# Tokenizer stage: query links two slots behind VectorE, variances finished in PSUM

## The chip, the cores and the metric

The kernel runs on one core of one Trainium2 chip. The metric is the device time in microseconds (us) of one execution. TensorE does the matmuls, VectorE, ScalarE and GpSimd the elementwise work, SyncE issues the DMAs. In the profile they are PE (with PEld for the weight loads), DVE, ACT, POOL and SP.

## The reference, cut to what matters

The reference is a chain of five layers over 64 images of 64 channels and 64x64 pixels. The change touches the first, the tokenizer. For every 4x4 patch it makes one token: the patch mean gives a query through a layer norm and a linear map, the 16 pixels give keys and values in the same way, a softmax over the 16 pixels in each of 8 heads weights the values, and the projected result is added to the patch mean.

```python
q = _ln(reduce_feats, ln_q_w, ln_q_b) @ Wq.T            # per patch
kv = _ln(unf, ln_kv_w, ln_kv_b) @ Wkv.T                 # per pixel
attn = softmax(einsum('bhpd,bhpnd->bhpn', q * scale, k), axis=-1)
aggre = einsum('bhpn,bhpnd->bhpd', attn, v)
return reduce_feats + aggre @ proj_w.T + proj_b
```

## The kernel before, in words

Two images lie side by side on the 128 partitions, so there are 32 pairs. Each pair has 4096 pixels, cut into 8 chunks of 512. The tokenizer is a software pipeline: one step per pair `n`, eight slots `j` in each step, and each engine has its own instruction list in the order that `step` writes out. Within a step, different stages belong to different pairs: the values of pair `n`, the softmax of `n + 1`, the keys of `n + 2` (one slot of them, by `SHIFT`, of `n + 1`), and the means, variances and query of pair `a = n + 3`.

In each slot TensorE makes a chunk of keys and of values from the pixels (`keys_and_values`); two PSUM banks each serve keys and values, so slot `j` waits until VectorE has used the banks of slot `j - 2`. VectorE multiplies the keys by the query (`key`) and the values by the softmax weights (`value`), GpSimd halves the products (`add_pixels`), and VectorE sums the rest (`reduce`). Between slots TensorE puts extra matmuls, in the order of its list: sums of pixels and squares with `var_sel` (`mean_mm`, `var_mm`), scores per head (`score_mm`), the query's centring, variance and linear map, and the output projection (`project`).

The query chain of pair `a` runs: GpSimd pools the pixels (`first_rows`, `pool_rest`) into `pooled`; TensorE centres it in slot 5; ScalarE squares (`query_square`); TensorE averages in slot 6; ScalarE takes the reciprocal root (`query_rstd`); VectorE multiplies (`query_norm`, at the end of its step); ScalarE applies gain and bias into `qa` (`query`); TensorE applies `tok_wq` in slot 7; ScalarE copies it to `qs`. VectorE also subtracts the squared mean from the mean square (`variance`) and adds `base` to the projection (`token`).

The softmax weights `share` go to DRAM and return spread over the rows of each head as `wide`, eight DMAs of 256 KB (`put_shares`, `spread_shares`); the next pair but three is loaded in two halves of 1 MB (`load`). All of these stand in one list on SyncE, and SyncE waits in that order.

Matmuls all carry line 254, because a helper issues them; they are told apart by their tiles.

Of the kernel before, what the change touches and what calls it, by code (L numbers as in the profile page):

```python
# [26 lines left out]
P = 128  # L27
# [50 lines left out]
def shape_constants():  # L78
# [3 lines left out]
    k.add("ident", eye)  # L82
    k.add("centre", twice(np.eye(C) - 1.0 / C))
# [111 lines left out]
SHIFT = 1  # L195


def tokenizer(nc, ctx, x, K, W, H, psum):
# [3 lines left out]
    HALF = PIX // 2  # L202

# [14 lines left out]
    qsq = sb("tok_qsq", TOK)  # L218
    qr = sb("tok_qr", TOK)
    qa, qn = qsq, qr  # L220
# [12 lines left out]
    z = sb("tok_z", TOK)  # L233
    wkc = sb("tok_wkc", P)
    wvc = sb("tok_wvc", P)
    wks, wvs = kq[:, 0:P], kq[:, P:2 * P]
    small = sb("tok_small", 4)
    lnq16, bv, pbz = small[:, 0:1], small[:, 1:2], small[:, 2:3]
# [4 lines left out]
    PROJ = QUERY  # L243
# [5 lines left out]
    names = ("prep_dve prep_pe prep_act prep2_pe prep2_act half quarter eighth pooled sq mean mean2 varq low0 var rstd qc qsq qv qr qn qa qq qs base "  # L249
# [33 lines left out]

    def keyed(n, s, j):

        return (n + 2, (s + 2) % NX, j - SHIFT) if j >= SHIFT else (n + 1, (s + 1) % NX, NCH + j - SHIFT)

# [3 lines left out]
    def _(sp):  # L291
# [24 lines left out]
        def step(n, i, s):  # L316
            more = there(n) and (not isinstance(n, int) or n + NX < NP)
            if more:
                sp.wait_ge(S["vx"], n * NCH + 4)
                load(s, 0, i * NX + (NX + s))  # L320
            if there(n + 1):
                put_shares(n + 1, (s + 1) % NX)
                for c in range(NCH):
# [8 lines left out]
    def _(pool):  # L332
        G = nc.gpsimd

        def first_rows(a, s, h):
# [4 lines left out]
            pool.wait_ge(S["pooled"], 2 * a + h)  # L340
            G.tensor_tensor(o, v[:, :, 0:2], v[:, :, 2:4], ALU.add).then_inc(S["half"], 1)  # L341

        def pool_rest(a, s, h):
# [3 lines left out]
            pool.wait_ge(S["half"], k)  # L347
            q = quarter[:, :].rearrange("p (h w) -> p h w", w=IMG)
            G.tensor_tensor(q, v[:, :, 0], v[:, :, 1], ALU.add).then_inc(S["quarter"], 1)
            pool.wait_ge(S["quarter"], k)  # L350
            q = quarter[:, :].rearrange("p (t j) -> p t j", j=4)
            e = eighth[:, :].rearrange("p (t j) -> p t j", j=2)
            G.tensor_tensor(e, q[:, :, 0:2], q[:, :, 2:4], ALU.add).then_inc(S["eighth"], 1)
            pool.wait_ge(S["eighth"], k)
            at = s * TOK + h * (TOK // 2)
            G.tensor_tensor(pooled[:, at:at + TOK // 2], e[:, :, 0], e[:, :, 1], ALU.add).then_inc(S["pooled"], 1)
# [16 lines left out]

        def step(n, i, s):
            a, sa = n + AHEAD, (s + AHEAD) % NX
            loads = 16 * (i + (s + AHEAD) // NX + 1)
            for j in range(NCH):
                if j == 0 and there(a):
                    pool.wait_ge(x_in[sa][0], loads)
                    pool.wait_ge(S["base"], past(a - 3))  # L380
                    pool.wait_ge(S["qc"], past(a - 3))
                    first_rows(a, sa, 0)
                if j == 1 and there(a):
                    pool_rest(a, sa, 0)
                if j == 2 and there(a):
                    pool.wait_ge(x_in[sa][1], loads)
                    first_rows(a, sa, 1)
                if j == 3 and there(n + 1):
                    weights_of(n + 1, (s + 1) % NX)
                if j == 4 and there(a):  # L390
                    pool_rest(a, sa, 1)
                if there(n):
                    add_pixels(n, j)

        steps(pool, step)

    @block.tensor
    def _(pe):

        pe.wait_ge(S["prep_dve"], 3)  # L400
        mm(ps[:, 0, 0:P], K("centre"), wks[:, :])
        mm(ps[:, 0, P:2 * P], K("centre"), wvs[:, :])
        mm(ps[:, 1, 0:1], W("tok_wv"), W("L0_tok_ln_kv_b")).then_inc(S["prep_pe"], 1)
        pe.wait_ge(S["prep_act"], 3)
# [3 lines left out]
        def mean_mm(a, s, h, loads):  # L408

            pe.wait_ge(x_in[s][h], loads)  # L410
            if h == 0:
                pe.wait_ge(S["mean2"], a)
            for g in range(4):
# [5 lines left out]
        def var_mm(a, h):  # L419

            pe.wait_ge(S["sq"], 4 * a + 2 * h + 2)
            if h == 0:
                pe.wait_ge(S["varq"], a)
            for g in range(4):
                last = mm(ps[32 * g:32 * g + 32, VAR, :], K("var_sel")[:, 32 * h:32 * h + 32], sq[:, g * CH:(g + 1) * CH],
                          start=(h == 0), stop=(h == 1))
            last.then_inc(S["var"], 1)

# [11 lines left out]
        def project(n):  # L440
            pe.wait_ge(S["zred"], n * NCH + NCH)
            pe.wait_ge(S["qs"], n + 4 if not isinstance(n, int) else min(n + 4, NP))
            mm(ps[:, PROJ, 0:TOK], W("tok_wp"), z[:, :]).then_inc(S["pj"], 1)

# [9 lines left out]
        def keys_and_values(n, s, j):  # L454

            m, ms, c = keyed(n, s, j)
            has_key, has_value = there(m), there(n)
            if has_key:
                pe.wait_ge(S["kq"], past(m * NCH + c - 1))
            if has_value:  # L460
                pe.wait_ge(S["zmul"], past(n * NCH + j - 1)).then_inc(S["free"], 1)
            for k in range(CH // (STRIDE * IMG)):
                if has_key:
                    for img in range(2):
                        last = quarter_mm(KEY[c % 2], wkc, ms, c, k, img, False)
# [8 lines left out]
        def step(n, i, s):  # L474
            a, sa = n + AHEAD, (s + AHEAD) % NX
            loads = 16 * (i + (s + AHEAD) // NX + 1)
            for j in range(NCH):
                keys_and_values(n, s, j)
                if j == 0 and there(a):
                    mean_mm(a, sa, 0, loads)  # L480
                if j == SHIFT and there(n + 1):
                    score_mm(n + 1, 1)
                if j == 2:
                    if there(n - 1):
                        project(n - 1)
                    if there(a):
                        var_mm(a, 0)
                if j == 3 and there(a):
                    mean_mm(a, sa, 1, loads)
                if j == 5:  # L490
                    if there(n + 2):
                        score_mm(n + 2, 0)
                    if there(a):
                        pe.wait_ge(S["pooled"], 2 * a + 2)
                        pe.wait_ge(S["qs"], a)
                        if there(n - 1):
                            pe.wait_ge(S["tok"], n)
                        mm(ps[:, QUERY, 0:TOK], K("centre"), pooled[:, sa * TOK:(sa + 1) * TOK]).then_inc(S["qc"], 1)
                if j == 6 and there(a):
                    pe.wait_ge(S["qsq"], a + 1)  # L500
                    mm(ps[:, QUERY, TOK:2 * TOK], K("mean"), qsq[:, :]).then_inc(S["qv"], 1)
                    var_mm(a, 1)
                if j == 7 and there(a):
                    pe.wait_ge(S["qa"], a + 1)
                    mm(ps[:, QUERY, TOK:2 * TOK], W("tok_wq"), qa[:, :]).then_inc(S["qq"], 1)

        steps(pe, step)
        project(NP - 1)

    @block.scalar  # L510
    def _(act):
# [4 lines left out]
        A(bv, ps[:, 1, 0:1], ACT.Copy).then_inc(S["prep_act"], 1)  # L516
        act.wait_ge(S["prep2_pe"], 1)
        A(pbz, ps[:, 1, 1:2], ACT.Identity, bias=W("L0_tok_proj_b")).then_inc(S["prep2_act"], 1)
        act.wait_ge(S["prep2_act"], 1)
        act.wait_ge(S["prep_dve"], 3)  # L520
# [13 lines left out]
        def rstd_of(m, s):  # L534
            r = rstd[:, (s % 2) * CH:(s % 2 + 1) * CH]
            act.wait_ge(S["varq"], m + 1)
            A(r, r, ACT.Relu).then_inc(S["low0"], 1)
# [3 lines left out]
        def base_of(m, s):  # L541
            act.wait_ge(S["pooled"], 2 * m + 2)
            act.wait_ge(S["tok"], past(m - 1))
# [3 lines left out]
        def query_square(a):  # L547
            act.wait_ge(S["qc"], a + 1)
            act.wait_ge(S["qq"], a)
            A(qsq[:, :], ps[:, QUERY, 0:TOK], ACT.Square, scale=1.0 / PX).then_inc(S["qsq"], 1)  # L550

        def query_rstd(a):
            act.wait_ge(S["qv"], a + 1)
            act.wait_ge(S["qa"], a)
            A(qr[:, :], ps[:, QUERY, TOK:2 * TOK], ACT.Abs_reciprocal_sqrt, bias=K("eps")).then_inc(S["qr"], 1)
# [6 lines left out]
        def query(a, s):  # L562
            act.wait_ge(S["qn"], a + 1)
            A(qa[:, :], qn[:, :], ACT.Identity, bias=W("L0_tok_ln_q_b"), scale=lnq16).then_inc(S["qa"], 1)  # L564
            act.wait_ge(S["qq"], a + 1)
            act.wait_ge(S["kq"], past((a - 1) * NCH))
            A(qs[:, (s % 2) * TOK:(s % 2 + 1) * TOK], ps[:, QUERY, TOK:2 * TOK], ACT.Copy, scale=float(C) ** -0.5).then_inc(S["qs"], 1)

        def step(n, i, s):
            a, sa = n + AHEAD, (s + AHEAD) % NX  # L570
            loads = 16 * (i + (s + AHEAD) // NX + 1)
            if there(a):
                squares(a, sa, 0, loads)
            if there(n):
                base_of(n, s)
            if there(n + 1):
                exp_pair(n + 1)
            if there(a):
                squares(a, sa, 1, loads)
                mean_square(a)  # L580
                query_square(a)
                query_rstd(a)
            if there(n + 2):
                rstd_of(n + 2, (s + 2) % NX)
            if there(a):
                query(a, sa)

        steps(act, step)

    @block.vector  # L590
    def _(dve):
        V = nc.vector
        V.tensor_scalar(wks[:, :], W("tok_wk"), W("L0_tok_ln_kv_w"), None, ALU.mult).then_inc(S["prep_dve"], 1)
        V.tensor_scalar(wvs[:, :], W("tok_wv"), W("L0_tok_ln_kv_w"), None, ALU.mult).then_inc(S["prep_dve"], 1)
        V.tensor_scalar(lnq16, W("L0_tok_ln_q_w"), 1.0 / PX, None, ALU.mult).then_inc(S["prep_dve"], 1)

        def query_norm(a):
            dve.wait_ge(S["qr"], a + 1)
            V.tensor_tensor(qn[:, :], ps[:, QUERY, 0:TOK], qr[:, :], ALU.mult).then_inc(S["qn"], 1)

        def key(m, s, c):
            if c == 0:
                dve.wait_ge(S["qs"], m + 1)
                dve.wait_ge(S["scored"], past(2 * m - 1))
            if c == 4:
                dve.wait_ge(S["scored"], 2 * m)
# [5 lines left out]
        def reduce(n, c):  # L612
            k = c % 4
            dve.wait_ge(S["zadd"], n * NCH + c + 1)
            if c == 0:
                dve.wait_ge(S["pj"], n)
# [1441 lines left out]
```

## Time and profile before

| what | us |
|---|---|
| median of 3 runs | 2484.04 (2482.51 to 2487.41) |
| profiled execution, its own time | 2488.81 |
| its span, first to last instruction | 2486.7 |
| tokenizer stage, first to last instruction | about 0 to 819 |
| mean granted TensorE clock over the span | 0.919 |

Busy time in the profile is the sum of instruction spans; an idle time stands with the instruction after it and with what released that instruction. Consecutive VectorE instructions overlap by some 0.08 us, so the distance from start to start is the better cost of one. The page's slices are 62 us wide; the tokenizer fills the first thirteen.

### The profile page before, as it was taken

The page shows a single profiled execution, that of the slowest core. Times are in us where ns is not written, and L with a number is a line of the kernel's source. Part 1 is how long each engine was busy: PE and PEld are TensorE (multiplying, and loading weights), DVE is VectorE, ACT ScalarE, POOL GpSimd, SP SyncE. Part 2 cuts the span into 40 slices and gives each one's busy share as a digit, 9 for nine tenths or more (in the row PEclk, how much of TensorE's full clock was granted, in tenths as well). Part 3 has the DMA queues.
Part 4 walks back from the last instruction along what each step waited for, and adds up shares of the span by engine and source line. Part 5 has one row for each costly group of instructions (what it writes and reads, how often), then busy time and mean ns, then how long its engine had stood idle before and what let it go on. Part 6 is the DMA issues. An engine that isn't in the chain of part 4 may idle for free. (4 is left out here: it accounts for less than half of the span.)

```text
span 2486.7 us, 39176 instructions
## 1 busy us (share of the span) xinstructions
PE 2024.7 (81%) x12588; PEld 944.7 (38%) x12604; DVE 1736.4 (70%) x3816; ACT 1360.5 (55%) x2426; POOL 604.3 (24%) x631
## 2 busy tenths in 40 slices
PE   6777777877777788887777678777779999999997
PEld 2222222222223565655444445555522222223232
DVE  2777678777688555555799765675667877777776
ACT  4444444444443577776677656656535555555553
POOL 5666667767675000000000001101100000000000
PEclk9988899899899789989899979989779999999999
DMA  4656565666655100000000100000000000000000
GB/s 186 185 170 186 175 183 175 186 191 186 194 164 141 25 1 0 0 0 0 1 0 0 26 1 1 0 0 0 1 0 5 5 8 4 8 8 4 8 5 13
DMA packets 72599, 152.20 MB, mean 61 GB/s; under 512 B 25168, under 2 KB 27216, under 8 KB 64080
## 3 DMA queue, kind: packets, MB, share of 16 engines
q1 hardware_dynamic: 72528, 151.30, 20.5%
q8 instruction: 39, 0.64, 0.1%
q14 instruction: 32, 0.26, 0.0%
HBM read 138.69 MB, written 12.58 MB: 61 GB/s over the span
## 5 line engine op out<-in xcount | busy, mean ns | idle before, releaser
L1860 DVE SCALAR_TENSOR_TENSOR mo_hid<-psum,mo_nb,mo_gbs 128x1024 f32<-128x1024 f32 x256 | 328.2, 1282 | 138.9 <-ACT mo_gbs L1729 98.2
L1729 ACT ACTIVATE mo_gbs<-psum 128x1024 f32<-128x1024 f32 x256 | 261.0, 1020 | 226.7 <-PE psum L1632 226.7
L254 PE MATMUL psum<-tok_x,tok_wkc 64*64 64x256 f32 x2048 | 303.8, 421 | 19.5 <-DVE tok_zp L623 18.8
L609 DVE TENSOR_TENSOR tok_kq<-psum,tok_qs 128x512 f32<-128x512 f32 x256 | 175.7, 686 | 194.6 <-PE psum L254 194.2
L254 PE MATMUL psum<-tok_x,tok_wvc 64*64 64x256 f32 x2048 | 303.4, 421 | 5.6 <-DVE tok_zp L623 5.6
L1647 PE MATMUL psum<-mo_hid,mo_w2c 128*64 128x512 f32 x1024 | 276.6, 618 | 7.5 <-DVE mo_hid L1860 5.3
L1641 PE MATMUL psum<-mo_hs,mo_stage 64*128 64x512 f32 x1024 | 264.1, 594 | 0.3 <-DVE mo_dsel L1915 0.3
L1381 POOL TENSOR_TENSOR ho_mr<-ho_vps,ho_tab 128x256 f32<-128x256 f32 x32 | 23.2, 726 | 927.0 <-ACT ho_vps L1330 926.9
L364 POOL TENSOR_TENSOR tok_zh<-tok_zp 128x256 f32<-128x256 f32 x256 | 194.2, 760 | 222.4 <-DVE tok_zp L623 222.4
L254 PEld LDWEIGHTS psum<-tok_x,tok_wkc 64*64 64x64 f32 x2048 | 134.8, 143 | 242.5 <-issue 209.0
L623 DVE TENSOR_TENSOR tok_zp<-psum,tok_wide 128x512 f32<-128x512 f32 x256 | 174.1, 680 | 2.6 <-DMA tok_wide<-tok_shared 2.4
L1787 POOL TENSOR_TENSOR mo_ya<-mo_ya,weights_sb 128x512 f32<-128x512 f32 x16 | 20.5, 1284 | 638.6 <-DVE mo_ya L1875 638.6
L341 POOL TENSOR_TENSOR tok_half<-tok_x 128x1024 f32<-128x1024 f32 x64 | 152.6, 2385 | 29.2 <-DMA tok_x<-x 28.0
L254 PEld LDWEIGHTS psum<-tok_x,tok_wvc 64*64 64x64 f32 x2048 | 133.0, 143 | 12.8 <-issue 10.8
L528 ACT ACTIVATE tok_sq<-tok_x 128x1024 f32<-128x1024 f32 x128 | 127.5, 1045 | 7.7 <-PE psum L254 4.7
L1647 PEld LDWEIGHTS psum<-mo_hid,mo_w2c 128*64 128x64 f32 x1024 | 50.7, 135 | 199.8 <-DVE mo_hid L1860 145.6
L532 ACT ACTIVATE tok_score<-tok_score 128x512 f32<-128x512 f32 x32 | 20.2, 630 | 176.6 <-DVE tok_score L645 176.6
L1632 PE MATMUL psum<-mo_gts,mo_sel 48*128 48x512 bf16 x512 | 100.3, 388 | 10.3 <-ACT mo_gbs L1729 7.4
L617 DVE TENSOR_REDUCE tok_z<-tok_zh 128x32 f32<-128x256 f32 x256 | 104.4, 409 | 0.5 <-POOL tok_zh L364 0.5
L1641 PEld LDWEIGHTS psum<-mo_hs,mo_stage 64*128 64x128 f32 x1024 | 99.9, 193 | 7.2 <-DVE mo_dsel L1915 0.8
L254 PE MATMUL psum<-tok_qsq,weights_sb 128*128 128x256 f32 x64 | 31.8, 590 | 80.9 <-ACT tok_qsq L564 80.9
L1632 PEld LDWEIGHTS psum<-mo_gts,mo_sel 48*128 48x128 bf16 x512 | 24.6, 93 | 177.9 <-ACT mo_gbs L1729 136.8
(295 smaller groups left out, 4284.6 us busy)
## 6 DMA issues: line engine op xcount, KB each, us to landing
tok_x<-x SPq DMA_DIRECT2D x64, 1024.0 KB, 5.2
tok_wide<-tok_shared SPq DMA_DIRECT2D x256, 256.0 KB, 4.8
tok_shared<-tok_share SPq DMA_DIRECT2D x32, 256.0 KB, 2.0
out<-mo_yb SPq DMA_DIRECT2D x64, 64.0 KB, 1.6
weights_sb<-weights_in SPq DMA_DIRECT2D x1, 1789.0 KB, 8.7
consts_sb<-consts SPq DMA_DIRECT2D x1, 1042.0 KB, 4.9
mo_stage<-experts_up SPq DMA_DIRECT2D x2, 512.0 KB, 6.4
mo_wdown<-experts_down SPq DMA_DIRECT2D x1, 512.0 KB, 8.9
```

The source lines that it names most:

```text
L254: return nc.tensor.matmul(out, lhsT, rhs, start=start, stop=stop, **kw)
L341: G.tensor_tensor(o, v[:, :, 0:2], v[:, :, 2:4], ALU.add).then_inc(S["half"], 1)
L364: G.tensor_tensor(eighths(zh[:, k * (CH // 2):(k + 1) * (CH // 2)]), v[:, :, 0:PX // 2], v[:, :, PX // 2:PX], ALU.add)\
L528: A(sq[:, c * CH:(c + 2) * CH], xt[:, at:at + 2 * CH], ACT.Square).then_inc(S["sq"], 1)
L609: V.tensor_tensor(patches(kq[:, c * CH:(c + 1) * CH]), patches(ps[:, KEY[c % 2], :]), over_pixels(qs[:, at:at + CP], CP), ALU.mult).then_i ...
L617: V.tensor_reduce(z[:, c * CP:(c + 1) * CP], eighths(zh[:, k * (CH // 2):(k + 1) * (CH // 2)]), AX.X, ALU.add).then_inc(S["zred"], 1)
L623: V.tensor_tensor(zp[:, (c % 4) * CH:(c % 4 + 1) * CH], ps[:, VALUE[c % 2], :], wide[:, c * CH:(c + 1) * CH], ALU.mult).then_inc(S["zmul"], 1)
L1632: m = mm(ps[:, GB + img, :], sel[lo:lo + PARTS * NE, P * e:P * e + P], gts[s][lo:lo + PARTS * NE, :], start=True, stop=True)
L1641: m = mm(ps[:, HID + 2 * (e % 2) + img, :], stage[lo:lo + 64, FF * e:FF * e + FF], hs[s][lo:lo + 64, :], start=True, stop=True)
L1647: m = mm(ps[64 * img:64 * img + 64, Y, :], w2c[:, C * e:C * e + C], hid[e % 2][:, UT * img:UT * img + UT], start=False, stop=(e == NE - 1))
L1729: A(images(gbs[e % 2]), ps[:, GB:GB + 2, :], ACT.Copy).then_inc(S["gbs"], 1)
L1860: V.scalar_tensor_tensor(images(hid[e % 2]), ps[:, at:at + 2, :], nb1[:, e:e + 1], images(gbs[e % 2]), ALU.max, ALU.mult)\
```

## The change

VectorE loses three kinds of work. `variance` goes: TensorE adds minus the squared mean onto the variance bank with a matmul by a minus-identity (`minus_square`), and ScalarE reads the bank by patches in its `Relu`. `token` goes: TensorE adds `base` with an identity matmul in `project`, and ScalarE copies the sum to `tokens`. `query_norm` goes to GpSimd, on a copy `qc` that ScalarE takes out of PSUM.

The query chain is done in two halves of 128 tokens, and its matmuls stand in new slots: centring in 2 and 6, variance in 4 and in 0 of the next step, the linear map in 7 and in 3 of the next step. The gain is folded into the weights (`wqs`) and the bias into ScalarE's copy (`bq`). The projection moves from slot 2 to slot 4 and to the bank of the means, `mean_mm` from slots 0 and 3 to 5 and 6, `var_mm` from 2 and 6 to 3 and to 0 of the next step, `score_mm` of the first half from 5 to 7. `SHIFT` goes: all keys are of pair `n + 2`.

GpSimd's `first_rows` is split into two parts, the pooling of the first half of the next pair starts in slots 5 to 7, and `add_pixels` comes one slot later. VectorE's last two `reduce` of a pair move into the next step. On SyncE the last two of the eight spreads come after the load of the second half.

```diff
         def minus_square(a):
+            pe.wait_ge(S["mean2"], a + 1)
+            mm(ps[:, VAR, :], K("minus"), mean2[:, :], start=False, stop=True).then_inc(S["varq"], 1)
...
+        def query_linear(a, h):
+            pe.wait_ge(S["qn"], 2 * a + h + 1)
+            pe.wait_ge(S["qcs"], 2 * a + h + 2 if not isinstance(a, int) else min(2 * a + h + 2, 2 * NP))
+            mm(ps[:, QUERY, TOK + h * HT:TOK + (h + 1) * HT], wqs[:, :], qn[:, h * HT:(h + 1) * HT]).then_inc(S["qq"], 1)
...
             for j in range(NCH):
                 keys_and_values(n, s, j)
-                if j == 0 and there(a):
-                    mean_mm(a, sa, 0, loads)
-                if j == SHIFT and there(n + 1):
+                if j == 0 and there(a - 1):
+                    query_variance(a - 1, 1)
+                    var_mm(a - 1, 1)
+                    minus_square(a - 1)
+                if j == 1 and there(n + 1):
                     score_mm(n + 1, 1)
-                if j == 2:
-                    if there(n - 1):
-                        project(n - 1)
+                if j == 2 and there(a):
+                    query_centre(a, sa, 0)
+                if j == 3:
+                    if there(a - 1):
+                        query_linear(a - 1, 1)
                     if there(a):
                         var_mm(a, 0)
-                if j == 3 and there(a):
+                if j == 4:
+                    if there(a):
+                        query_variance(a, 0)
+                    if there(n - 1):
+                        project(n - 1, s - 1)
+                if j == 5 and there(a):
+                    mean_mm(a, sa, 0, loads)
+                if j == 6 and there(a):
+                    query_centre(a, sa, 1)
                     mean_mm(a, sa, 1, loads)
-                if j == 5:
+                if j == 7:
+                    if there(a):
+                        query_linear(a, 0)
                     if there(n + 2):
                         score_mm(n + 2, 0)
...
             for j in range(NCH):
-                m, ms, c = keyed(n, s, j)
-                if there(m):
-                    key(m, ms, c)
+                if there(n + 2):
+                    key(n + 2, s + 2, j)
+                if j == 2 and there(n + 1):
+                    shifted(n + 1)
+                if j == 4 and there(n + 1):
+                    shares(n + 1)
                 if there(n):
                     value(n, j)
-                    if j > 1:
-                        reduce(n, j - 2)
                 if j == 1 and there(n + 1):
-                    normed_scores(n + 1, (s + 1) % NX)
...
+                    normed_scores(n + 1, s + 1)
+                if j == 3 and there(n + 1):
+                    denominator(n + 1)
+                if j < 2:
                     if there(n - 1):
-                        token(n - 1, i, s - 1)
-                if j == 4 and there(n + 1):
-                    denominator(n + 1)
-                    shares(n + 1)
-            if there(a):
-                query_norm(a)
-            if there(n):
-                reduce(n, NCH - 2)
-            if there(a):
-                variance(a, sa)
-            if there(n):
-                reduce(n, NCH - 1)
+                        reduce(n - 1, s - 1, NCH - 2 + j)
+                elif there(n):
+                    reduce(n, s, j - 2)
...
+                if j == 0:
+                    if there(a):
+                        columns(a, sa, 0)
+                    if there(n - 1):
+                        add_pixels(n - 1, NCH - 1)
+                    if there(a - 1):
+                        query_norm(a - 1, 1)
                 if j == 1 and there(a):
+                    first_rows(a, sa, 1, loads, 0)
+                if j > 0 and there(n):
+                    add_pixels(n, j - 1)
+                if j == 1 and there(a):
+                    first_rows(a, sa, 1, loads, 1)
+                if j == 2 and there(n + 1):
                     weights_of(n + 1, (s + 1) % NX)
+                if j == 3 and there(a):
+                    second_rows(a, 1)
                 if j == 4 and there(a):
+                    columns(a, sa, 1)
+                    query_norm(a, 0)
...
+                for c in range(NCH - 2):
                     spread_shares(n + 1, (s + 1) % NX, c)
             if more:
                 sp.wait_ge(S["vx"], n * NCH + NCH)
                 load(s, 1, i * NX + (NX + s))
+            if there(n + 1):
+                for c in range(NCH - 2, NCH):
+                    spread_shares(n + 1, (s + 1) % NX, c)
```

## Rows read from the trace of the kernel before

**Rows 1.** The page: the span, and the busy share of PE in 40 slices.
```profile
span 2486.7 us, 39176 instructions
...
PE   6777777877777788887777678777779999999997
```

**Rows 2.** Timeline of VectorE: start, duration; first and last of 28 consecutive L641, one per pair.
```profile
94.58 0.69 DVE L641 TENSOR_REDUCE tok_top<-tok_score 128x32 f32<-128x512 f32 x1
...
759.15 0.69 DVE L641 TENSOR_REDUCE tok_top<-tok_score 128x32 f32<-128x512 f32 x1
```

**Rows 3.** Busy time by engine between these: PE, PEld, DVE, ACT, POOL, clock, DMA share.
```profile
94.58:759.15 664.57, 509.52 (x4969) 187.66 (x4970) 491.18 (x918) 296.18 (x405) 454.51 (x461) 0.90 0.61 181
```

**Rows 4.** Waits in the same stretch: engine, line, releaser; total us, times, longest.
```profile
DVE tok_kq L609 <- PE psum L254: 166.2, 112, 4.0
...
PE psum L254 <- ACT tok_qsq L564: 72.1, 27, 2.7
PE psum L254 <- POOL tok_pooled L356: 65.8, 27, 4.0
...
PE psum L254 <- DVE tok_zp L623: 14.2, 12, 1.6
```

**Rows 5.** Busy time in stretches of 2 us behind the end of one step; columns as Rows 3.
```profile
410.00:412.00 2.00, 0.00 (x0) 0.00 (x0) 2.00 (x6) 0.28 (x1) 0.90 (x2) 0.99 1.06 257
412.00:414.00 2.00, 1.63 (x6) 0.81 (x10) 0.99 (x4) 0.61 (x3) 2.00 (x1) 0.50 1.04 257
```

**Rows 6.** Timeline of TensorE's weight loads: the first load of each of six groups.
```profile
413.52 0.18 PEld L254 LDWEIGHTS psum<-tok_x,tok_wkc 64*64 64x64 f32 x2 [0.65 <-issue]
...
415.43 0.16 PEld L254 LDWEIGHTS psum<-tok_x,consts_sb 128*32 128x32 f32 x8 [0.76 <-issue]
...
417.45 0.16 PEld L254 LDWEIGHTS psum<-tok_kq,consts_sb 128*32 128x32 f32 x8 [0.39 <-issue]
418.45 0.14 PEld L254 LDWEIGHTS psum<-tok_x,tok_wkc 64*64 64x64 f32 x2 [0.84 <-issue]
...
419.47 0.30 PEld L254 LDWEIGHTS psum<-tok_z,weights_sb 128*128 128x128 f32 x2 [0.39 <-issue]
420.10 0.16 PEld L254 LDWEIGHTS psum<-tok_sq,consts_sb 128*32 128x32 f32 x8 [0.33 <-issue]
```

**Rows 7.** Timeline of VectorE: one key, value, reduce and the next key.
```profile
400.02 0.68 DVE L609 TENSOR_TENSOR tok_kq<-psum,tok_qs 128x512 f32<-128x512 f32 x1
400.62 0.68 DVE L623 TENSOR_TENSOR tok_zp<-psum,tok_wide 128x512 f32<-128x512 f32 x1
401.22 0.41 DVE L617 TENSOR_REDUCE tok_z<-tok_zh 128x32 f32<-128x256 f32 x1
401.54 0.68 DVE L609 TENSOR_TENSOR tok_kq<-psum,tok_qs 128x512 f32<-128x512 f32 x1
```

**Rows 8.** Groups in the stretch of Rows 3: count, busy us, mean ns, idle before.
```profile
L364 POOL TENSOR_TENSOR tok_zh<-tok_zp 128x256 f32<-128x256 f32 x217 | 165.2, 763 | 184.9 <-DVE tok_zp L623 184.9
...
L341 POOL TENSOR_TENSOR tok_half<-tok_x 128x1024 f32<-128x1024 f32 x54 | 128.8, 2385 | 13.4 <-DMA tok_x<-x 13.1
...
L349 POOL TENSOR_TENSOR tok_quarter<-tok_half 128x512 f32<-128x512 f32 x54 | 72.4, 1340 | 0.0
...
L356 POOL TENSOR_TENSOR tok_pooled<-tok_half 128x128 f32<-128x128 f32 x55 | 28.9, 526 | 4.3
```

**Rows 9.** The line L645 (`shifted`): shortest, median and longest in ns.
```profile
L645 DVE TENSOR_TENSOR tok_score<-tok_score,tok_top x32: 681/1006/2465, 53.6 to 797.5; 128x512 f32<-128x512 f32 x32
```

**Rows 10.** Timelines of VectorE and SyncE: share, the spreads, the second half's load.
```profile
404.32 0.69 DVE L658 TENSOR_TENSOR tok_share<-tok_attn,tok_rden 128x512 f32<-128x512 f32 x1 [0.20 <-DVE tok_rden L652]
...
407.49 5.01 SPq L309 DMA_DIRECT2D tok_wide<-tok_shared  x8
412.74 0.39 SPq L294 DMA_DIRECT2D tok_x<-x  x1
```

**Rows 11.** The load issued at 412.74: us from issue to landing.
```profile
DMA to landing us min/median/max: 7.9/7.9/7.9
```

More of the change, by code:

```diff
@@ L82, in shape_constants @@
     k.add("ident", eye)
+    k.add("minus", -eye)
     k.add("centre", twice(np.eye(C) - 1.0 / C))
@@ L248, in tokenizer @@
     shared = nc.dram_tensor("tok_shared", (2, P, CH), F32, kind="Internal").ap()
-    names = ("prep_dve prep_pe prep_act prep2_pe prep2_act half quarter eighth pooled sq mean mean2 varq low0 var rstd qc qsq qv qr qn qa qq qs base "
+    names = ("prep_dve prep_pe prep_act prep2_pe prep2_act half quarter eighth pooled sq mean mean2 varq low0 var rstd qc qcs qsq qv qr qn qq qs base "
              "kx kq scored s1 top shifted exp den rden er share vx zmul zadd zred pj tok free")
@@ L333, in _, with first_rows @@
         G = nc.gpsimd
-        def first_rows(a, s, h):
+        def first_rows(a, s, h, loads, part):
             at = s * PIX + h * HALF
@@ L339, in first_rows, with second_rows, columns @@
             o = half[:, :].rearrange("p (h i w) -> p h i w", i=2, w=IMG)
-            pool.wait_ge(S["pooled"], 2 * a + h)
+            n = HALF // (STRIDE * IMG) // 2
+            if part == 0:
+                pool.wait_ge(x_in[s][h], loads)
+                pool.wait_ge(S["pooled"], 2 * a + h)
+            v, o = v[:, part * n:(part + 1) * n], o[:, part * n:(part + 1) * n]
             G.tensor_tensor(o, v[:, :, 0:2], v[:, :, 2:4], ALU.add).then_inc(S["half"], 1)
-        def pool_rest(a, s, h):
+        def second_rows(a, h):
             k = 2 * a + h + 1
             v = half[:, :].rearrange("p (h i w) -> p h i w", i=2, w=IMG)
-            pool.wait_ge(S["half"], k)
             q = quarter[:, :].rearrange("p (h w) -> p h w", w=IMG)
+            pool.wait_ge(S["half"], 2 * k)
             G.tensor_tensor(q, v[:, :, 0], v[:, :, 1], ALU.add).then_inc(S["quarter"], 1)
-            pool.wait_ge(S["quarter"], k)
+        def columns(a, s, h):
+            k = 2 * a + h + 1
             q = quarter[:, :].rearrange("p (t j) -> p t j", j=4)
             e = eighth[:, :].rearrange("p (t j) -> p t j", j=2)
+            pool.wait_ge(S["quarter"], k)
             G.tensor_tensor(e, q[:, :, 0:2], q[:, :, 2:4], ALU.add).then_inc(S["eighth"], 1)
+            at = s * TOK + h * HT
             pool.wait_ge(S["eighth"], k)
-            at = s * TOK + h * (TOK // 2)
-            G.tensor_tensor(pooled[:, at:at + TOK // 2], e[:, :, 0], e[:, :, 1], ALU.add).then_inc(S["pooled"], 1)
+            pool.wait_ge(S["base"], past(a - 3))
+            pool.wait_ge(S["qc"], past(2 * a - 6))
+            G.tensor_tensor(pooled[:, at:at + HT], e[:, :, 0], e[:, :, 1], ALU.add).then_inc(S["pooled"], 1)
         def add_pixels(n, c):
@@ L377, in step @@
             for j in range(NCH):
-                if j == 0 and there(a):
[L379 to L382, printed above, removed]
-                if j == 1 and there(a):
[L384 to L387, printed above, removed]
@@ L389, in step @@
+                if j == 2 and there(n + 1):
                     weights_of(n + 1, (s + 1) % NX)
+                if j == 3 and there(a):
+                    second_rows(a, 1)
                 if j == 4 and there(a):
-                    pool_rest(a, sa, 1)
-                if there(n):
-                    add_pixels(n, j)
+                    columns(a, sa, 1)
+                    query_norm(a, 0)
+                if j == 5 and there(a + 1):
+                    first_rows(a + 1, s, 0, 16 * (i + 2), 0)
@@ L395, in _ @@
+                if j == 6 and there(a + 1):
+                    first_rows(a + 1, s, 0, 16 * (i + 2), 1)
+                if j == 7 and there(a + 1):
+                    second_rows(a + 1, 0)
+        for part in range(2):
+            first_rows(0, 0, 0, 16, part)
+        second_rows(0, 0)
         steps(pool, step)
+        add_pixels(NP - 1, NCH - 1)
     @block.tensor
     def _(pe):
-        pe.wait_ge(S["prep_dve"], 3)
+        pe.wait_ge(S["prep_dve"], 4)
         mm(ps[:, 0, 0:P], K("centre"), wks[:, :])
@@ L412, in mean_mm @@
                 pe.wait_ge(S["mean2"], a)
+                if there(a - 4):
+                    pe.wait_ge(S["tok"], a - 3)
             for g in range(4):
@@ L536, in rstd_of @@
             act.wait_ge(S["varq"], m + 1)
-            A(r, r, ACT.Relu).then_inc(S["low0"], 1)
+            act.wait_ge(S["er"], past(m - 1))
+            act.wait_ge(S["s1"], past(m - 1))
+            n = STRIDE * IMG
+            for k in range(CH // n):
+                at = (s % 2) * CH + k * n
+                v = rstd[:, at:at + n].rearrange("p (w i j) -> p w i j", i=STRIDE, w=SIDE, j=STRIDE)
+                last = A(v, by_patch(ps[:, VAR, :], k), ACT.Relu)
+            last.then_inc(S["low0"], 1)
             act.wait_ge(S["low0"], m + 1)
@@ L571, in step @@
             loads = 16 * (i + (s + AHEAD) // NX + 1)
+            if there(a - 1):
+                query_rstd(a - 1, 1)
+                rstd_of(a - 1, (sa - 1) % NX)
             if there(a):
                 squares(a, sa, 0, loads)
+                query_square(a, 0)
+            if there(n + 1):
+                exp_pair(n + 1)
+            if there(a - 1):
+                query_out(a - 1, (sa - 1) % NX, 1)
+            if there(n - 1):
+                token(n - 1, i, s - 1)
+            if there(a):
+                query_rstd(a, 0)
+            if there(a):
+                squares(a, sa, 1, loads)
+                query_square(a, 1)
+                mean_square(a)
             if there(n):
                 base_of(n, s)
-            if there(n + 1):
-                exp_pair(n + 1)
             if there(a):
[L579 to L584, printed above, removed]
-            if there(a):
-                query(a, sa)
+                query_out(a, sa, 0)
         steps(act, step)
+        token(NP - 1, NP // NX - 1, NX - 1)
     @block.vector
```

152 lines of the change are left out of this document (72 added, 80 removed).

## Prediction

> **What bounds the kernel now.** First the page: of the 2486.7 us span the tokenizer is the left third, where TensorE is busy seven or eight tenths, against nine in the last stage [rows 1]. Only this third is touched. Next, one row per pair of the same VectorE instruction gives the period: (759.15 - 94.58) / 27 = 24.61 us [rows 2]. Then the busy time of each engine in that stretch, divided by 27: VectorE 18.2 us, GpSimd 16.8, ScalarE 11.0 of 24.6 [rows 3]. No engine is full, so the period is made of waits, and the view of the waits says which. VectorE stands 166.2 / 27 = 6.2 us per pair for TensorE's matmuls, and TensorE stands (72.1 + 65.8 + 14.2) / 27 = 5.6 us, nearly all for the query chain: 2.7 for ScalarE's `qa` and 2.4 for GpSimd's `pooled` [rows 4]. These two are in series with everything, since TensorE takes its list in order and keys and values are queued behind the query's matmuls.
>
> TensorE's own work is read from the first weight loads of neighbouring groups while it waits for nothing [rows 6]: keys and values of one slot 1.02 us, a group of 512 columns 1.00, a 128x128 matmul over 256 columns 0.63. A pair has 8 of the first, 6 of the second and 4 of the third: 8.16 + 6.00 + 2.52 = 16.7 us. With the waits that is 22.3; the other 2.3 us are the clock. While TensorE stood at the end of a step the granted clock was still 0.99, and in the 2 us in which it began again 0.50, which is 1.2 of 2.4 GHz [rows 5]; there the same keys and values took 415.43 - 413.52 = 1.91 us [rows 6].
>
> **The change, part by part.**
>
> *TensorE, added work.* The minus-identity matmul has 512 columns at 128x128. Its nearest rows are the 512-column group (1.00) and two matmuls of 256 (1.26). I take 1.05, nearer the first, because it is one instruction pair; the whole range counts below. The identity matmul onto `base` is as large as the projection: 0.63, or 0.37 if only its columns count (256 columns more cost 1.00 - 0.63). The three query matmuls become six of 128 columns: at least half of 0.63, at most 0.63 each; by the same slope 0.63 - 0.19 = 0.44, which adds 6 x 0.44 - 3 x 0.63 = 0.75 (ends 0 and 1.9). None can be below nothing, for all stand in one list. Sum 16.7 + 1.05 + 0.63 + 0.75 = 19.1 us, with ends 18.1 and 20.5.
>
> *TensorE, waits.* Each link gets a matmul slot of its own, one or more slots behind the instruction that feeds it, so 5.1 us of query waits should go, and the 2.3 us of half clock that follow them. What is late next is found by walking a step from TensorE's slot 0. Its slots take 3.51, 2.02, 1.46, 2.46, 2.72, 2.02, 2.46 and 2.46 us; so slot 4 could begin at 9.45. VectorE's instructions start 0.60 us apart, a reduce 0.32 [rows 7], and the first comes some 1.1 us behind the start of its slot. In slot 1 it begins at 4.6 and does key, value, normed scores (which come just as the scores are there), maximum and reduce until 7.5; then the key of slot 2, `shifted`, and value 2. `shifted` has a shortest time of 0.68 and a longest of 2.47 us [rows 9]; I take 1.4, between median and longest. Value 2 then starts at 9.45, TensorE may go on 0.8 later, at 10.25, and has waited 0.8 (0 and 1.9 at the ends). No other slot finds its bank taken. So this loop gives 19.9 us, and 19.1 to 21.0.
>
> *VectorE* loses four instructions of 256 columns; a reduce of that width takes 0.41 [rows 7]. 18.2 - 1.6 = 16.6 us: covered by TensorE. Of the reduces moved into the next step, the last is due before `project` in slot 4, over two slots later.
>
> *ScalarE* gets six more instructions, at most about 0.42 each by the same row: 11.0 + 2.5 = 13.5 us. It now waits in the middle of its step for `project` (slot 4), with `query_rstd`, the second squares and the second `query_square` queued behind; by the walk these are done about 18 us after slot 0, and `query_linear` in slot 7 asks for them at about 19. That is the thinnest cover on this engine, 1 us.
>
> *GpSimd* gets two `query_norm` of 128 columns, at 0.53 as the pooling of that width, and `first_rows` in two parts, at 2 x 1.34 - 2.39 = 0.29 more each [rows 8]: 16.8 + 1.1 + 0.6 = 18.5 us. It is nearly full, but below TensorE.
>
> *SyncE* decides when its second half of pixels comes. Now the share starts at 404.32, eight spreads go out from 407.49 on, the load goes out at 412.74 [rows 10] and lands 7.9 later [rows 11]: 16.3 us behind the share. With six spreads ahead, it is earlier by two issue steps (5.01 / 8 x 2 = 1.3) to two sixths of the 13.1 us that 3 MB took (0.5 MB: 2.2). The DMA queues are full there (share 1.04 [rows 5]), so I take nearly the latter: 14.3. Behind the landing GpSimd, in its order, has two parts of `first_rows`, four `add_pixels`, `weights_of`, the second rows and the columns: 2 x 1.3 + 4 x 0.72 + 1.34 + 1.34 + 1.2, less overlap, about 9.2 us [rows 8]. Then TensorE centres (0.44), does `mean_mm` (1.0) and slot 7 (2.46), and the share of the step after starts 13.6 us behind its slot 0, by the walk. Sum 14.3 + 9.2 + 0.1 + 3.9 + 13.6 = 41.1 us, and this loop spans two steps: 20.5 us per pair. It is the longer of the two, so I forecast 20.5. The spread that the next values wait for lands earlier than they start, by about 1 us. The two spreads placed behind the load serve slots 6 and 7 of the next step, some 15 us later: nothing.
>
> **How the time follows.** 24.6 - 20.5 = 4.1 us for 27 periods, and one more at each side counted together as one: 28 x 4.1 = 115 us. Filling and draining hold no full step, and I set them at nothing, within 6 us. The profiled execution had 2488.8 us, so 2374 of its kind; it lay 4.8 above the median, and from the median 2484 - 115 = 2369.
>
> **The rivals.**
>
> *All gaps hide* (the loop through the pixels is short by 2 us, `shifted` meets a free GpSimd). TensorE's work alone sets 19.1: 28 x 5.5 = 154, 2330 us. For it: the clock was still 0.99 while TensorE stood [rows 5], so a shorter stand may leave it up. Against: the same load, pooling and list order.
>
> *GpSimd and VectorE collide.* `shifted` took 0.68 us or up to 2.47 with the same shape [rows 9], so something outside it holds it, and GpSimd is to be busy 18.5 of 20.5. If each `shifted` and each `shares` (both read two SBUF tiles) waits out one GpSimd instruction of 1.3 us, the share comes 1.9 us later and GpSimd's part of the loop grows by some 1.5: 44.5 / 2 = 22.2 us, 28 x 2.4 = 67, 2417 us. Against: splitting `first_rows` takes the 2.39 us instruction away. The Trainium skill, GPSIMD Engine Reference, Key points, says that GpSimd shares its SBUF interfaces with VectorE and contends with instructions of two SBUF inputs; by that rule this rival would be the usual case, and the spread of rows 9 agrees that it happens, the median (1.01) that it is not the whole.
>
> *The wait only moves.* The six query matmuls stand at the head of TensorE's list and each waits for GpSimd or ScalarE; if two come late by as much as now (2.7 and 2.4), the period stays 24.6: 2484 us.
>
> *Slower.* One place decides: centring of the second half in slot 6, behind the pixels. If the second half lands some 19.5 us behind the share, instead of 14.3, the loop gives 20.5 + 2.6, and if TensorE's stand is then long enough that the clock falls as now, 2.3 more: 25.4 us, 2506 us. The point from which it decides is a landing at about 18 us. Now it is 16.3 with more ahead of it, which speaks against it; the denser step speaks for it.
>
> **Chances.** Forecast (19.6 to 21.3 us per pair) 0.52; all gaps hide 0.13; collision 0.20; the wait moves 0.05; slower 0.10. Low end 2330, the time of the second; high end 2430, just past the third; below and above these about 2 in 10 remain. Faster by over 0.2% (5 us, about what a measurement of this kernel can tell) 0.85, within it 0.05, slower 0.10.
>
> **What would show it.** Right: the maximum (now L641) comes every 20.5 us; TensorE waits under 1 us per pair for query tiles and about 1 for VectorE's value 2; the clock in the stretch is above 0.97 instead of 0.90; VectorE is busy about 16.6 of 20.5 and GpSimd about 18.5, with waits for pixels ahead of its second `first_rows`. Wrong: a query tile as the first releaser of TensorE; a clock still near 0.9; `shifted` near 2 us in most pairs; or a minus-identity matmul far above 1.05 us.

## The result

The changed kernel takes 2453.31 us (median of 7 runs, 2451.38 to 2466.75) against 2484.04 (7 runs, 2473.92 to 2489.84) for the kernel before: a ratio of 0.9892, 95% interval 0.9863 to 0.9920. It is faster by 31 us where 115 were forecast, and 2453 lies above the range. The profiled execution took 2462.4 us, 9 above its median.

### The profile page after: what moved, and what is told of

The parts are those of the page before. It is cut to its first block and busy times, and to the rows that moved or that the text cites. A ratio compares the mean times of both kernels' runs of the same rounds, so it can differ in the third digit from the quotient of the medians.

```text
span 2460.6 us, 40492 instructions
## 1 busy us (share of the span) xinstructions
PE 2068.2 (84%) x12926; PEld 987.9 (40%) x12926; DVE 1678.6 (68%) x3689; ACT 1389.2 (56%) x2617; POOL 629.4 (26%) x759
## 3 DMA queue, kind: packets, MB, share of 16 engines
q8 instruction: 85, 1.39, 0.2%
## 5 line engine op out<-in xcount | busy, mean ns | idle before, releaser
L257 PE MATMUL psum<-tok_x,tok_wkc 64*64 64x256 f32 x2048 | 290.1, 400 | 91.3 <-DVE tok_zp L709 49.2
L257 PE MATMUL psum<-tok_x,tok_wvc 64*64 64x256 f32 x2048 | 287.8, 401 | 3.8 <-DVE tok_zp L709 3.7
L347 POOL TENSOR_TENSOR tok_half<-tok_x 128x512 f32<-128x512 f32 x128 | 163.4, 1279 | 112.0 <-DMA tok_x<-x 111.8
L1845 POOL TENSOR_TENSOR mo_ya<-mo_ya,weights_sb 128x512 f32<-128x512 f32 x16 | 20.5, 1283 | 638.2 <-DVE mo_ya L1933 638.2
L257 PEld LDWEIGHTS psum<-tok_x,tok_wvc 64*64 64x64 f32 x2048 | 125.8, 137 | 12.1 <-issue 9.9
L355 POOL TENSOR_TENSOR tok_quarter<-tok_half 128x512 f32<-128x512 f32 x64 | 89.6, 1401 | 0.5
L627 ACT ACTIVATE tok_qr<-psum,consts_sb 128x128 f32<-128x128 f32 x64 | 23.5, 367 | 116.1 <-PE psum L257 115.8
```

What stands on the lines that cost most here:

```text
L257: return nc.tensor.matmul(out, lhsT, rhs, start=start, stop=stop, **kw)
```

## The profile after

The page first: the span, and the packets that bring instructions (queue, packets, MB, share).

```profile
span 2460.6 us, 40492 instructions
...
q8 instruction: 85, 1.39, 0.2%
```

The page of before has 39 such packets on this queue, and none between 260 and 750 us. Now there are 85, in every part of the tokenizer. Next the period, read as in [rows 2]: the timeline of VectorE, one maximum per pair, for one turn of the loop and the step ahead of it.

```profile
315.87 0.69 DVE L719 TENSOR_REDUCE tok_top<-tok_score 128x32 f32<-128x512 f32 x1
...
352.24 0.69 DVE L719 TENSOR_REDUCE tok_top<-tok_score 128x32 f32<-128x512 f32 x1
...
371.33 0.69 DVE L719 TENSOR_REDUCE tok_top<-tok_score 128x32 f32<-128x512 f32 x1
...
394.62 0.69 DVE L719 TENSOR_REDUCE tok_top<-tok_score 128x32 f32<-128x512 f32 x1
...
414.38 0.69 DVE L719 TENSOR_REDUCE tok_top<-tok_score 128x32 f32<-128x512 f32 x1
...
450.80 0.69 DVE L719 TENSOR_REDUCE tok_top<-tok_score 128x32 f32<-128x512 f32 x1
```

Three steps take 19.1, 23.3 and 19.8 us, about the 20.5 forecast, and the fourth 36.4. The engines' loops hold four pairs (`steps`), and the long step comes five times, 98.6 to 99.5 us apart, once for each jump back. The waits from 150 to 720 us (total, times, longest) and the timeline of TensorE and VectorE in the long step say who stands:

```profile
DVE tok_kq L694 <- PE psum L257: 154.4, 72, 10.6
...
POOL tok_half L347 <- DMA tok_x<-x: 80.3, 19, 6.7
...
PE psum L257 <- issue: 41.1, 10, 5.7
PE psum L257 <- DVE tok_zp L709: 36.8, 40, 2.4
...
PE psum L257 <- POOL tok_pooled L368: 14.6, 15, 1.1
```

```profile
338.40 0.50 PE L257 MATMUL psum<-tok_x,tok_wkc 64*64 64x256 f32 x2 [4.20 <-issue]
...
343.79 0.69 PE L257 MATMUL psum<-tok_x,tok_wkc 64*64 64x256 f32 x2 [4.11 <-issue]
...
344.94 0.69 DVE L694 TENSOR_TENSOR tok_kq<-psum,tok_qs 128x512 f32<-128x512 f32 x1 [10.49 <-PE psum L257]
```

Of the query waits of [rows 4], TensorE's wait for ScalarE is gone from this list, and the one for GpSimd's `pooled` is down from 2.4 to some 0.6 us per pair. In their place TensorE stands ten times, two for each jump, 2.7 to 5.7 us each, with nothing to wait for that the profile shows ("issue"). That it has no instruction then is a guess at this point; runs 1 to 5 test it. Busy time in stretches of 2 us there (columns as in [rows 3]):

```profile
336.00:338.00 2.00, 0.00 (x0) 0.00 (x0) 0.00 (x0) 0.00 (x0) 1.05 (x2) 1.00 0.96 278
338.00:340.00 2.00, 1.28 (x9) 0.68 (x10) 0.00 (x0) 0.00 (x0) 0.00 (x0) 0.66 1.02 335
340.00:342.00 2.00, 0.00 (x0) 0.00 (x0) 0.00 (x0) 0.00 (x0) 0.00 (x0) 0.50 0.77 170
342.00:344.00 2.00, 0.21 (x4) 0.21 (x6) 0.00 (x0) 0.00 (x0) 0.00 (x0) 0.50 0.03 11
```

Apart from the end of GpSimd's work and a few matmuls of TensorE between its two stands, no compute engine works here. The DMA queues are full with pixels and spreads up to 340 us (share 0.96 to 1.02) and empty by 342 (0.03), and the clock falls to 0.50 (1.2 GHz). Instruction packets start at 335.2 and 341.3 us, 2.5 to 3.2 us ahead of the two new starts at 338.4 and 343.8; two more of this step lie at 328.0 and 345.5.

## The experiments

**1 to 5: is it the jump back, and why only now?** TensorE's loop body, counted in the traces from one jump back to the next (a matmul of this kernel is two loads and two matmuls, as the counts of [rows 3] confirm: (4969 + 4970) / 27 x 4 = 1472 per turn), has 1591 instructions before and 1702 after. Run 1 writes TensorE's list out for all pairs, run 2 does so for the kernel before, run 3 makes the body of the kernel before as long as the new one.

```diff
         def steps(eng, step, flat=False):
+        if flat:
+            for n in range(-AHEAD, NP):
+                step(n, n // NX, n % NX)
+            return
...
-        steps(pe, step)
+        steps(pe, step, flat=True)
```

```diff
+                if j in (5, 7) and not isinstance(n, int):
+                    for _ in range(28):
+                        pe.wait_ge(S["prep_act"], 3)
```

> The changed kernel with TensorE's list written out for all 32 pairs instead of a loop of four pairs; nothing else differs. Theory A (every fourth pair is 34 to 36 us long because TensorE's loop body no longer stays in its instruction store and is fetched again behind the full DMA queues at the jump back): the five long periods go to about 21 us, 5 x 15 = 75 us less than 2453, so 2370 to 2390. Rival B (the long period is the late second half of the pixels, whose wait stands in the same place): the list is the same in order, so 2453 stays within 5 us.

Measured: 2417.1 us, ratio to before 0.9717 (0.9682 to 0.9751), no step above 25.0 us. Rival B falls: the order is the same, and the long steps are gone. But the gain was 36, not 63 to 83.

> The kernel before with TensorE's list written out in the same way: the control. Theory A: its loop body was fetched once and stayed, since no instruction packet is seen from 260 to 750 us, so nothing is won: 2484 within 8 us (a few us more if fetching in line is not hidden). Rival B says the same here; a gain of more than 15 us would say that the loop itself costs, whatever its size.

Measured: 2503.6 us, 1.0078 (1.0051 to 1.0105). Nothing is won, as theory A says; that it costs 19 us was not expected. Six instruction packets come in every 100 us, but no stand of TensorE's matmuls with "issue" appears among its waits; ten steps are longer than 27 us, where the kernel before has five. Whether the fetching causes them, no run shows.

> The kernel before with 56 more waits per pair half and slot (112 instructions in the loop body, all on a count long reached), placed ahead of two waits in which TensorE stands 2.4 and 2.7 us anyway; the body is then as long as the changed kernel's, 1703 against 1591. Theory A: instruction packets appear in every turn of the loop, and at least 4 of 5 turns become longer by 5 to 15 us: 2484 + 25 to 75. Rival B: the waits are hidden and no long period appears: 2484 to 2492.

Measured: 2503.7 us, 1.0089 (1.0059 to 1.0120), with no step above 29.0 us (the kernel before has up to 29.8) and no instruction packet between 300 and 700 us. So the length alone (A1) is not the cause: 1703 instructions stay. The 19 us must come with the added waits, less well hidden than both theories had it; by what way is open (TensorE's wait for VectorE's `tok_zp` from 150 to 750 us grows from 11.6 to 40.0 us, the one for `pooled` falls from 62.3 to 45.3). What differs from the changed kernel is where in its block of instructions the loop begins. Runs 4 and 5 move that start by 104 instructions (two waits make one), in the changed kernel and in the padded one before:

```diff
         pe.wait_ge(S["prep2_act"], 1)
+        for _ in range(208):
+            pe.wait_ge(S["prep_dve"], 4)
```

> The changed kernel with 104 more instructions on TensorE ahead of its loop (waits on a count long reached, while it has nothing to do); the loop itself is the same, 1702 instructions. Theory A2 (what decides is how many blocks of 256 instructions the loop body touches: the loop of 1702 begins at another place in its block than the loop of 1591 or the padded one of 1703, and touches one block more than the store keeps; 104 more instructions ahead bring its start to where theirs is): no instruction packets from the second turn on, no turn of 34 us, and no cost of streaming as in the list written out: 2395 to 2415. Rival A1 (its length alone is too much): packets and long turns stay, 2453 or a few us more.

Measured: 2405.9 us, 0.9676 (0.9643 to 0.9708). 104 instructions more, and the kernel is 47 us faster than as it was changed. No instruction packet comes from 300 to 600 us.

> The padded kernel before (body 1703) with the same 104 instructions ahead of its loop. Theory A2: its body now touches one block more, so instruction packets come in every turn and its five jumps back stall: 2504 + 30 to 75. Rival A1: nothing changes, 2504 within 8 us.

Measured: 2558.0 us, 1.0288 (1.0249 to 1.0327): the same 104 instructions cost the padded kernel 54 us. Its DMA view from 400 to 500 us has the packets that run 3 has not:

```profile
q8 instruction: 7, 0.11, 0.5%
```

So theory A2 holds both ways: the same five jumps stand or do not stand with the place of the loop. A packet brings 256 instructions: in run 1, TensorE goes through 9718 between the first and the last of the 39 packets from 150 to 680 us, 9718 / 38 = 255.7. Counted in the traces, the loop is set up behind 2062 instructions before and in run 3, 2184 in the changed kernel, 2288 in run 4 and 2166 in run 5. A store that keeps seven blocks of 256 fits all five (1703 instructions touch seven from 90 of the 256 places, else eight), if the first instruction of the trace lies at a suitable place of its block; which place that is no trace shows, so the seven are worked out, not seen.

**6 to 9, 13 and 14: what binds without the stall?** Run 4 is the base here. Two of its maxima, 25 periods apart, its busy times between them (columns as in [rows 3]) and its waits from 150 to 720 us:

```profile
113.19 0.69 DVE L721 TENSOR_REDUCE tok_top<-tok_score 128x32 f32<-128x512 f32 x1
...
651.63 0.69 DVE L721 TENSOR_REDUCE tok_top<-tok_score 128x32 f32<-128x512 f32 x1
```

```profile
113.19:651.63 538.44, 478.13 (x4855) 200.42 (x4851) 417.59 (x750) 299.62 (x526) 443.73 (x525) 0.98 0.69 207
```

```profile
DVE tok_kq L696 <- PE psum L257: 102.2, 78, 3.1
POOL tok_half L347 <- DMA tok_x<-x: 86.8, 25, 5.3
...
PE psum L257 <- DVE tok_zp L711: 43.3, 55, 1.8
...
PE psum L257 <- POOL tok_pooled L368: 23.7, 22, 1.1
```

538.44 / 25 = 21.5 us per pair. The clock is up (0.98), and GpSimd waits 3.3 us per pair for pixels. Run 6 puts SyncE's order back (all eight spreads ahead of the second half), and runs 7, 8, 13 and 14 leave four, two, three and one ahead of it:

```diff
-                for c in range(NCH - 2):
+                for c in range(2):
                     spread_shares(n + 1, (s + 1) % NX, c)
...
-                for c in range(NCH - 2, NCH):
+                for c in range(2, NCH):
```

> The kernel of the run with 104 instructions ahead of the loop, with all eight spreads again ahead of the second half of the pixels on SyncE, as before the change. Theory P (what is left above TensorE's own work is the loop share, spreads, second half of pixels, pooling, centring, share, which spans two steps): the half lands 1.3 to 2.2 us later, so the period grows by 0.6 to 1.1 us: 15 to 30 us more than that run. Rival Q (GpSimd is simply full; its waits for pixels are slack): no difference within 6 us.

Measured: 2424.6 us, 19 more than run 4: theory P.

> The kernel of the run with 104 instructions ahead of the loop (2406 us), with four spreads ahead of the second half of the pixels on SyncE and four behind it (there: six and two). Theory P (the loop share, spreads, pixels, pooling, centring, share over two steps is what is left): the half lands 1 to 2 us earlier, GpSimd's waits for pixels shrink and the period by up to 1 us: 2380 to 2395. Rival Q (the pixels are not what binds): 2406 within 6 us.

Measured: 2407.0 us (0.9678, 0.9657 to 0.9699), no gain: rival Q's number, and a miss for P.

> The same with two spreads ahead and six behind. Theory P: the load cannot go out before the last matmul of slot 7, so little more is won than with four, and the third to eighth spread now come behind 1 MB of pixels: VectorE's values of slots 2 to 4 of the next step begin to wait for them: between 2385 and 2420, not below the run with four. Rival R (only the pixels matter): below the run with four by 5 us or more.

Measured: 2360.3 us (0.9485, 0.9465 to 0.9506), 46 less than run 4: rival R, and a miss for P's time. No value's wait for its spread stands among its waits.

> Three spreads ahead of the second half of the pixels, five behind, between the runs with four (2407) and two (2360). Theory P (what counts is the landing of the second half behind the share: about 14 to 15.5 us with four and six, 12.3 with two): a time between them, 2370 to 2398. Rival S (a step: with four spreads the two-step loop falls into unequal steps of 19 and 23 us, with two it runs in equal ones of 20): either end, 2407 or 2360 within 6 us.

Measured: 2381.3 us (0.9588, 0.9551 to 0.9625), between: theory P.

> One spread ahead, seven behind. With two, the load already waits for the last matmul of slot 7, so it can't go out earlier, and only 256 KB less stand ahead of it: at most 1 us earlier on landing, half of it per pair. Theory P: 2345 to 2360. Rival T (VectorE's value of slot 1 waits for its spread, now behind 1 MB of pixels): 2370 or more.

Measured: 2355.9 us (0.9487, 0.9452 to 0.9522): P. Counted from eight ahead to one, the times are 2425, 2406, 2407, 2381, 2360 and 2356. The share, the load of the second half and GpSimd's first use of it, in the timelines of run 4 and then of run 8:

```profile
446.75 1.26 DVE L738 TENSOR_TENSOR tok_share<-tok_attn,tok_rden 128x512 f32<-128x512 f32 x1
...
454.47 0.39 SPq L293 DMA_DIRECT2D tok_x<-x  x1
...
462.51 1.28 POOL L347 TENSOR_TENSOR tok_half<-tok_x 128x512 f32<-128x512 f32 x1 [5.04 <-DMA tok_x<-x]
```

```profile
420.30 1.27 DVE L738 TENSOR_TENSOR tok_share<-tok_attn,tok_rden 128x512 f32<-128x512 f32 x1
...
426.07 0.34 SPq L293 DMA_DIRECT2D tok_x<-x  x1
...
432.67 1.28 POOL L347 TENSOR_TENSOR tok_half<-tok_x 128x512 f32<-128x512 f32 x1 [1.65 <-DMA tok_x<-x]
```

In these rows GpSimd starts on the pixels 15.8 us behind the share in run 4 and 12.4 in run 8. The row of run 4 is one of its longest waits (5.04 us against 3.3 per pair); on the mean of pairs 6 to 26, from eight spreads ahead to one, the distance is 16.6, 15.5, 15.4, 14.0, 12.9 and 11.3 us. From GpSimd's start to the share two steps on it is 27.2 to 28.1 us on the mean of each of the six runs, so two steps take 44.1, 42.9, 43.1, 41.5, 40.0 and 39.5. That is the loop of theory P, and it also says why four spreads gain nothing against six: the load goes out 0.8 us sooner behind the share (6.8 against 7.6) but takes 0.6 longer to land (8.5 against 7.9). Why it takes longer stays open.

Run 9 takes the wait away altogether:

```diff
-            at = s * PIX + h * HALF
+            at = s * PIX
...
-                pool.wait_ge(x_in[s][h], loads)
+                pool.wait_ge(x_in[s][0], loads)
```

> The kernel of the run with 104 instructions ahead of the loop, in which GpSimd pools the first half of the pixels twice and so never waits for the second half; the second half of every pooled sum is left out, so the tokens are others. Theory P: GpSimd's waits for pixels (3.3 us per pair) go, and the period falls from 21.5 to what TensorE's list and the wait behind the maximum's subtraction give, 20.0 to 20.7: 2365 to 2390. Rival Q (GpSimd is full and only waits elsewhere): 2406 within 6 us.

Measured: 2341.8 us, lower than P expected. The maxima now come 19.4 us apart, 27 periods from the first of these rows to the second:

```profile
111.82 0.69 DVE L721 TENSOR_REDUCE tok_top<-tok_score 128x32 f32<-128x512 f32 x1
...
634.54 0.69 DVE L721 TENSOR_REDUCE tok_top<-tok_score 128x32 f32<-128x512 f32 x1
```

```profile
111.82:634.54 522.72, 505.98 (x5246) 214.05 (x5246) 438.56 (x811) 321.80 (x567) 464.04 (x562) 1.00 0.77 228
```

```profile
PE psum L257 <- DVE tok_zp L711: 16.1, 39, 0.8
```

TensorE is busy 506 of these 522.7 us and waits 16.1 / 27 = 0.6 us per pair for value 2. What is left, 18.8 us, is its own list (19.1 forecast). From 150 to 720 us that wait is 22.3 us, half of run 4's.

**10: what the variances in PSUM bring.**

```diff
-                    minus_square(a - 1)
...
+                if j == 1 and there(n + 2):
+                    variance(n + 2, s + 2)
```

> One part undone in the kernel of the run with 104 instructions ahead of the loop: the variances are subtracted on VectorE again, ahead of the key of slot 1, and the minus-identity matmul goes; the start of TensorE's loop in its block is kept by 24 more waits ahead of it. Theory V (the matmul costs TensorE 1.05 us, and VectorE's 0.75 us, put in ahead of slot 2, makes the wait of TensorE's slot 4 longer by the same): 2406 - 28 x 0.3 = 2398, within 10 us. Rival W (TensorE's list alone counts): 2377. Rival X (VectorE's order counts, the matmul is hidden): 2427.

Measured: 2402.9 us (0.9654, 0.9631 to 0.9677), 3 less than run 4, which the two intervals do not tell apart. Rivals W and X fall. TensorE's wait for `tok_zp` from 150 to 720 us is 52.1 us, against 43.3 in run 4:

```profile
PE psum L257 <- DVE tok_zp L705: 52.1, 50, 2.5
```

The number is theory V's, but this wait grew by 0.3 us per pair where V took 0.75. So the minus-identity matmul is worth nothing here in this place; that its cost and its gain cancel as V has it is not shown, for run 4 is bound by the loop through the pixels, and no run tries this with the pixels early. The gain of run 4 comes from elsewhere: run 6, with SyncE's old order, is still 62 us below the kernel before, measured beside it at 2486.8. The links of the query chain are the likely source, but no run undoes them alone.

## Why the prediction was wrong, step by step

**What bounds the kernel: right.** With the links moved, the wait for ScalarE left the list of TensorE's waits and the one for `pooled` fell to 1 us per pair; in run 4 the clock came back to 0.98. VectorE is busy 16.7 us per pair there (16.6 forecast), GpSimd 17.7 (18.5).

**TensorE's added work: right.** The first weight loads of neighbouring groups in run 4:

```profile
413.19 0.30 PEld L257 LDWEIGHTS psum<-tok_mean,consts_sb 128*128 128x128 f32 x2 [0.84 <-issue]
414.24 0.14 PEld L257 LDWEIGHTS psum<-tok_x,tok_wkc 64*64 64x64 f32 x2 [0.76 <-issue]
...
421.86 0.30 PEld L257 LDWEIGHTS psum<-tok_z,weights_sb 128*128 128x128 f32 x2
...
422.92 0.14 PEld L257 LDWEIGHTS psum<-tok_x,tok_wkc 64*64 64x64 f32 x2 [0.33 <-issue]
```

```profile
417.29 0.30 PEld L257 LDWEIGHTS psum<-tok_pooled,consts_sb 128*128 128x128 f32 x2 [0.39 <-issue]
417.70 0.14 PEld L257 LDWEIGHTS psum<-tok_x,tok_wkc 64*64 64x64 f32 x2
```

The minus-identity takes 1.05 us, as taken; projection and identity together 1.06 instead of 1.26; a query matmul 0.41 instead of 0.44. The list is then about 18.8 us instead of 19.1, which run 9 bears out.

**The step that failed is one that was not there.** The sum priced every added instruction by its time on the engine and none by its place in the instruction store. "24.6 - 20.5 = 4.1 us for 27 periods" took every period as equal, while the loop has a jump back every fourth. Run 4 against the changed kernel puts this at 47 us of the 84 that were missing. The page of before had the queue with its 39 packets; that it was silent inside the loop was the thing to see. The Trainium skill, Runtime: NRT & Kernel Launch, Instruction fetch mechanics, gives TensorE a store of 128 KiB filled in blocks of 16 KiB, 256 instructions, and says that a taken branch whose target is outside the current window of two pages forces a fetch before execution goes on. The packets agree (1.39 MB / 85 = 16.4 KB), and so do the stands at the jumps of the changed kernel and of run 5. The same section of the Trainium skill calls the store a FIFO whose prefetch is purely sequential, with no cache that gains from locality; the runs contradict that, for the loops before and of runs 3 and 4 jump back without being fetched again.

**The loop through the pixels: right in kind, short in size.** It was taken as the longest, and runs 6 to 9, 13 and 14 show it is. "I take nearly the latter: 14.3" is 15.5 on the mean of pairs 6 to 26 in run 4: 1.2 us short. The 16.3 it started from was one pair; on the same mean the landing before is 16.8 behind the share. From there 1.3 us were won, the lower end of what was weighed: the load goes out 1.9 us sooner (7.6 behind the share against 9.5) but takes 0.6 longer to land (7.9 against 7.3). The rest of the loop, 9.2 + 0.1 + 3.9 + 13.6 = 26.8, is 27.3. Two steps are so 42.9 us instead of 41.1, which is 0.9 per pair of the 1.0 by which 21.5 exceeds 20.5. The wait of slot 4, taken as 0.8, is 43.3 us over some 26 pairs of run 4, 1.6, but half of it goes with the pixels (run 9), so that half stood in their loop rather than beside it. Between run 4 and the forecast lie 37 us; counted by the profiled executions, 2374 forecast and 2405.4 in run 4, it is 31. The 25 periods hold 26 of these. The other 5 are the step behind them: the next maximum comes 25.9 us later, at 677.51, and in that step the clock is at 0.50 from 664 to 670 us.

**The rivals.** "All gaps hide" is nearly what run 9 gives (19.4 us, 2342 against 2330), but only with the wait for the second half taken out, and "collide" happened in part: in run 4 `shares` takes 1.26 us in the row shown and 1.0 in the mean of its line, where it took 0.69 [rows 10] and 0.76 in the mean. Neither decided. The slower case did not come: its landing point of 18 is not reached, for the second half lands 14.5 to 17.5 us behind the share in the changed kernel and at most 16.5 in run 4 (pairs 6 to 26).

## What to carry to other kernels

Before adding instructions to a loop, look at the packets that fetch instructions: if there are none inside the loop now, it is held, and some hundred instructions more, or a longer list ahead of the loop, can lose that. Then every jump back can make the engine stand, here 2.7 to 5.7 us twice where the DMA queues were full (behind empty queues no run tries it), and shifting the start of the loop by some satisfied waits can win it back. When a wait is taken out of one engine's list, write down the next loop through DMA as well, and measure its largest transfer by moving it in the queue's order: here four places in one list were worth 46 us.

## What was not expected of the hardware

104 instructions that do nothing, ahead of a loop, made one kernel 47 us faster and another 54 us slower. Writing the list out, which has no jump, cost 19 us in the kernel before and left the changed one 11 us behind run 4. And 28 satisfied waits (14 instructions) at each of two places per step, ahead of stands of 2.4 and 2.7 us, still cost 19 us.
